# Moving batch 1's projections to the first steps of the last layer

### What is the reference?

```python
def _L1_attn_ref(x, Wq, bq, Wk, bk, Wv, bv, Wo, bo):
    b, t, d = x.shape
    def proj(W, bias):
        return (x @ W.T + bias).reshape(b, t, H, HD).transpose(0, 2, 1, 3)
    q, k, v = (proj(Wq, bq), proj(Wk, bk), proj(Wv, bv))
    cos, sin = rope_tables(t, HD, x.dtype)
    q = q * cos + rotate_half(q) * sin
    k = k * cos + rotate_half(k) * sin
    attn = jnp.einsum('bhqd,bhkd->bhqk', q, k) * scale
    attn = jax.nn.softmax(attn, axis=-1)
    out = jnp.einsum('bhqk,bhkd->bhqd', attn, v)
    return out.transpose(0, 2, 1, 3).reshape(b, t, d) @ Wo.T + bo
```

### What does the change do?

Each batch gets its own list of steps. Those of batches 2 and 3 are the steps of before; batch 1's go from 24, 25, 32, 33 and 41 to 1, 2, 9, 10 and 15. Its q rotation follows at step 3, its k rotation at step 27 (step 34 before), and the values' bias at step 17. The store of batch 1's q rows is issued after group 0's maxima are moved, that of its k rows after group 1's, as before.

```diff
-FRONT_AT = (24, 25, 32, 33, 41)
+FRONT_AT = {1: (1, 2, 9, 10, 15), 2: (88, 89, 96, 97, 105), 3: (152, 153, 160, 161, 169)}
+TURN_K_AT = {1: 27, 2: 98, 3: 162}
...
+def front_at(s):
+
+    for b in FRONT_AT:
+        if s in FRONT_AT[b]:
+            return b, FRONT_AT[b].index(s)
+    return -1, -1
...
-        if b < B and s % 64 in FRONT_AT:
+        if front_at(s)[0] > 0:
             clock += 2 * FOUR
...
-                if G % 4 == 1 and G // 4 + 1 < B:
-                    store_rows(G // 4 + 1, 0)
-                    store_rows(G // 4 + 1, 1)
+                if G in (0, 5, 9):
+                    store_rows((0, 5, 9).index(G) + 1, 0)
+                if G in (1, 5, 9):
+                    store_rows((1, 5, 9).index(G) + 1, 1)
...
-                b = s // 64 + 1
-                if b < B:
-                    if s % 64 == FRONT_AT[1] + 1:
-                        front(b, 0)
-                    if s % 64 == FRONT_AT[3] + 1:
+                b, piece = front_at(s - 2)
+                if piece == 4:
+                    values(b)
+                b, piece = front_at(s - 1)
+                if piece == 1:
+                    front(b, 0)
+                for b in TURN_K_AT:
+                    if s == TURN_K_AT[b]:
                         front(b, 1)
-                    if s % 64 == FRONT_AT[4] + 2:
-                        values(b)
...
-                b = s // 64 + 1
-                if b < B:
-                    if s % 64 in FRONT_AT[0:4]:
-                        project(b, FRONT_AT.index(s % 64))
-                    if s % 64 == FRONT_AT[4]:
-                        values(b)
+                b, piece = front_at(s)
+                if 0 <= piece < 4:
+                    project(b, piece)
+                if piece == 4:
+                    values(b)
```

More of the change, by code:

```diff
@@ L124, in first_pair @@
     for q in range(s):
-        piece, b = unit_at(q)[1], q // 64 + 1
+        piece = unit_at(q)[1]
         n += 2 * (0 <= q - LAG < STEPS) + 2 * (piece == UP) + (piece == DOWN) + (list_at(q) >= 0) + (piece == TURN)
-        n += b < B and q % 64 in FRONT_AT
+        n += front_at(q)[0] > 0
         n += q - LAG >= 67 and (q - LAG - 67) % 64 == 0
@@ L1007, in _ @@
                     keep_x_in(u)
-                b = s // 64 + 1
-                if b < B:
-                    if s % 64 in FRONT_AT[0:4]:
-                        keep_qk(b, FRONT_AT.index(s % 64))
-                    if s % 64 == FRONT_AT[4]:
-                        keep_v(b)
+                b, piece = front_at(s)
+                if 0 <= piece < 4:
+                    keep_qk(b, piece)
+                if piece == 4:
+                    keep_v(b)
                 if r >= 67 and (r - 67) % 64 == 0:
```

### Where does the old version spend its time?

The page is one execution under the profiler, slowest core; times in us unless marked ns, Lnnn a source line. Parts: engine busy times, 40 slices in busy tenths (PEclk is TensorE's granted clock), DMA queues, the critical chain, the costliest instruction groups (busy, mean ns, idle before and its releaser), DMA issues.

```text
span 1766.8 us, 21189 instructions
## 1 busy us (share of the span) xinstructions
PE 1391.8 (79%) x7736; PEld 577.6 (33%) x7736; DVE 1390.2 (79%) x2233; ACT 990.4 (56%) x1240; POOL 728.1 (41%) x433
## 2 busy tenths in 40 slices
PE   3577857867784786467898988898999988899866
PEld 2344444434443345122222323332333332332211
DVE  5699779969979999898888767778777877787711
ACT  3255635565564553004666655667556767567686
POOL 0489458749847843002410226422245422222220
PEclk8699969988997998557989989999999999999988
DMA  7345345324513422200210111321113211110120
GB/s 246 97 143 168 95 156 175 99 72 156 166 49 130 168 84 87 72 1 18 94 40 21 25 32 44 84 44 32 25 25 102 50 23 35 37 34 12 20 61 24
DMA packets 76259, 134.54 MB, mean 76 GB/s; under 512 B 10806, under 2 KB 44598, under 8 KB 76054
## 3 DMA queue, kind: packets, MB, share of 16 engines
q1 hardware_dynamic: 61564, 116.41, 21.2%
q0 software_dynamic: 14592, 16.79, 5.2%
HBM read 107.35 MB, written 32.11 MB: 79 GB/s over the span
## 4 chain that ended last, share of the span: by engine, by line
PE 39%; DVE 32%; issue 14%; ACT 11%; POOL 3%; DMA 1%; SPq 0%; DVEq 0%; POOLq 0%; ACTq 0%
DVE top L1436 11%; PE ps L1944 10%; PE ps L1922 6%; ACT big L939 6%; DVE h_ring L1094 5%; PE ps L1932 4%; PE ps L1993 3%; DVE hc_ring L1101 3%; PE ps L2003 3%; PE ps L1677 2%; PE ps L1778 2%; POOL h_ring L507 2%; DVE places L1416 1%; DVE xn_all L1060 1%; DVE dt_ L1155 1%
## 5 line engine op out<-in xcount | busy, mean ns | idle before, releaser
L1436 DVE TENSOR_REDUCE top<-ps 128x1 f32<-128x512 f32 x1024 | 646.4, 683 | 185.8 <-PE ps L1922 182.4
L939 ACT ACTIVATE big<-ps 128x1024 f32<-128x1024 f32 x512 | 493.7, 1027 | 321.6 <-PE ps L1932 319.6
L507 POOL TENSOR_TENSOR h_ring<-dtx,b_ring 128x1024 f32<-128x1024 f32 x128 | 310.9, 2441 | 83.7 <-DVE hc_ring L1101 53.0
L1922 PE MATMUL ps<-k_op,q_op 48*128 48x512 bf16 x1024 | 278.7, 412 | 80.0 <-DVE top L1436 73.3
L1094 DVE TENSOR_TENSOR_SCAN h_ring<-ps,h_ring 128x1024 f32<-128x1024 f32 x128 | 288.7, 2276 | 7.2 <-ACT ps L713 5.9
L1944 PE MATMUL ps<-big,v_grp 128*32 128x512 f32 x2048 | 287.7, 635 | 4.7 <-ACT o_T L947 4.0
L644 POOL DMA_INDIRECT acc_dram<-y_out,row x64 | 100.8, 1574 | 421.7 <-DVE y_out L1482 381.8
L1932 PE MATMUL ps<-q_op,k_op 51*128 51x512 bf16 x1024 | 206.1, 401 | 53.6 <-ACT big L939 38.5
L713 ACT ACTIVATE ps<-dt_,a_neg 128x1024 f32<-128x1024 f32 x128 | 143.8, 1128 | 132.4 <-DVE h_ring L1094 120.7
L1922 PEld LDWEIGHTS ps<-k_op,q_op 48*128 48x128 bf16 x1024 | 66.2, 94 | 394.1 <-DVE top L1436 326.3
L1677 PE MATMUL ps<-hc_ring,ident 128*128 128x512 f32 x384 | 185.2, 607 | 0.0
(11 more groups left out here) (236 smaller groups left out, 1696.0 us busy)
## 6 DMA issues: line engine op xcount, KB each, us to landing
b_ring<-b_dram SPq DMA_DIRECT2D x128, 512.0 KB, 3.8
q_op<-ops_dram SPq DMA_DIRECT2D x32, 192.0 KB, 3.6
k_op<-ops_dram SPq DMA_DIRECT2D x32, 192.0 KB, 4.5
ops_dram<-qk_parts SPq DMA_DIRECT2D x7, 768.0 KB, 3.6
w<-in_w POOLq DMA_DIRECT2D x16, 256.0 KB, 3.7
ops_dram<-qk_parts SPq DMA_DIRECT2D x7, 512.0 KB, 4.5
x_all<-in_x SPq DMA_DIRECT2D x4, 512.0 KB, 7.3
xn_all<-slots_dram SPq DMA_DIRECT2D x4, 512.0 KB, 6.1
```

The lines of the kernel that those rows point to most:

```text
L507: nc.gpsimd.tensor_tensor(h_sb[i], dtx[:, h], b_sb[i], ALU.mult).then_inc(S("bx_ready"), 1)
L939: A(big[r % 2][:, 2 * pair:2 * pair + 2].rearrange("p j c -> p (j c)"), banks(bank, 2), ACT.Exp, scale=HD ** -0.5).then_inc(S("exp_done"), 1)
L1436: V.tensor_reduce(top2[:, c, h * NBLK + k:h * NBLK + k + 1], b_, AX_X, ALU.max).then_inc(S("top_done"), 1)
L1922: M(bank("top_done", n + 1), q_op[r, o, k * P:(k + 1) * P], k_op[r, o, cols[c]], start=True, stop=True).then_inc(S("s_ps"), 1)
```

### What were the times without the change?

| | before |
|---|---|
| time, median of 3 runs | 1767.7 us |
| profiled execution, its time | 1768.61 us |
| profiled execution, span | 1766.8 us |
| TensorE busy (matmuls) | 1391.8 us, 79% |
| VectorE busy | 1390.2 us, 79% |
| ScalarE busy | 990.4 us, 56% |
| GpSimd busy | 728.1 us, 41% |
| mean granted TensorE clock | 0.903 |

### Faster or slower?

Change in run time: +1.1%.

| | before | after |
|---|---|---|
| time, median | 1767.4 us (4 runs, 1764.65 to 1769.6) | 1786.0 us (4 runs, 1779.3 to 1792.94) |
| ratio, 95% interval | | 1.0106 (1.006 to 1.0153) |
| profiled execution: time, span | 1768.61, 1766.8 us | 1789.74, 1787.9 us |
| mean granted clock there | 0.903 | 0.899 |

The kernel became 18.6 us slower.

The account below looks back on a forecast made before the run. The prediction took VectorE to bound the first steps, where batch 1's pieces go, and TensorE the later steps they leave. Sum: 1767.7 + 14 (added) - 8 (given back) = 1773.7 us, range 1762 to 1784.

Parts of the forecast that it names:

- VectorE sets the first steps, so a piece of TensorE put there is added time: Steps 1 to 15: VectorE, busy 9.69 of 10 us, sets the step; a TensorE piece delays the next scores 4.8 us.
- The pieces cost 14 us, about 3 us each, mostly at half clock: Five TensorE pieces in steps 1 to 15: 15 to 17 us at half clock, 5 at full; 14 us expected.
- The strongest way to faster: Pieces at steps 1 and 2 raise the clock to 1.00 for the other three: 8 us added, 12 back, 1763.5 us.
- The rotation on GpSimd has tens of us to spare and sets no step: Batch 1's rotation on GpSimd, in the first steps: tens of us to spare, and it sets no step.
- 8 us come back in steps 24 to 41, since TensorE bounds them: Steps 24 to 41: 12 us of TensorE removed, 5 to 10 us regained before VectorE takes over; 8 us expected.

### Why was the prediction right and wrong?

The forecast was 1773.7 us (1762 to 1784), slower; measured were 1786.0 us, slower and above the range.

**Main cause.** The change made the kernel slower by 18.6 us because steps 0 to 21, where only the first pass runs and VectorE sets the pace, grew from 86.25 to 107.0 us, and nothing came back later. About 13 us of that are GpSimd's two rotations, which follow the projections into those steps and hold up VectorE's short instructions on SBUF; about 7 us are waits for TensorE's five pieces (the four projections and the values). The rotations alone, put into the kernel before at those steps, lengthened the stage by 12.9 us and the kernel from 1765.5 to 1781.25 us; the projections and values alone, with the rotations held back to the second pass, lengthened it by 7.4 us.

Point by point:

- *VectorE sets the first steps, so a piece of TensorE put there is added time.* Right. VectorE's maxima, which never waited for TensorE there before, now waited 7.1 us for it.
- *The pieces cost 14 us, about 3 us each, mostly at half clock.* Right in kind, twice too large. The first piece of each pair took 3.71 and 3.76 us instead of 4.8; as it ended the clock rose from 0.50 to 1.00, and the next took 1.97 us. VectorE's idle times were 2.07 and 0.30 us for the pieces of steps 1 and 2, 2.34 and 0.30 for those of steps 9 and 10, and 2.10 for the values.
- *The strongest way to faster: the clock rises at steps 1 and 2 and stays up for the other three pieces, and 12 us come back.* It rose but did not stay: it was at 0.50 again from 741 us on, and the pieces of steps 9 and 15 began at 0.50. The waits came near this path's 8 us all the same; the 12 us did not come back.
- *The rotation on GpSimd has tens of us to spare and sets no step.* This is the step that failed. GpSimd has the time, but its instructions delay those of another engine. In steps 0 to 21 VectorE's 218 instructions took 96.45 us after, 82.82 before. An instruction on 128 x 32 integers that takes 0.19 us took 2.22, and ended 0.04 us behind the rotation product that ran beside it. In the rotations' old place, 829.9 to 843.7 and 856.5 to 870.2 us, VectorE did only maxima out of PSUM (0.68 us each, with or without GpSimd), so the trace of before showed no cost. The Trainium skill, SBUF — State Buffer, "Who interferes with whom", says that VectorE instructions with two SBUF inputs, or in a two-port mode, contend with GpSimd for a shared port pair, and that the later one blocks until the first has ended, while reductions never contend. The trace agrees: the 2.22 us instruction reads two SBUF tensors; one with an input in PSUM ran in 0.18 us, and the maxima in 0.68 us, beside GpSimd. Instructions with a single SBUF input were held up as well (0.29 us became 2.09); whether these were in a two-port mode no trace shows.
- *8 us come back in steps 24 to 41, since TensorE bounds them.* Wrong: 0.0 us in the profiled execution (127.20 us for steps 22 to 59 before and after). With batch 1's projections, values, copies and rotations left out of the kernel altogether it took 1764.7 us, within 0.1% of before. TensorE did bound part of those steps: the first 14 became 4.4 us shorter without the pieces (40.3 us at a mean clock of 0.95). But then the clock went to 0.50, and the next 12 steps took 45.1 us instead of 39.5. In the changed kernel it was low earlier: the first 14 steps, with the same 225 matmuls as without the pieces, took 44.1 us at 0.84. That the clock itself costs the time is shown by two kernels without the pieces but with score matmuls repeated: with 36 more the stage took 140.4 us at a mean clock of 0.83, with 72 more 127.6 us at 0.94. So the forecast missed that the clock, 1.00 in its rows, would not be 1.00 in the same steps afterwards. Why it fell is open. Even with a high clock all through, 8 us would have been too much: the shortest times measured for the three parts of the stage without the pieces and without repeated matmuls, 40.3, 40.4 and 41.7 us, make 122.4 us, 4.8 less than before (an estimate). The Trainium skill, TensorE: Matmul & The Clock Gate, "What's actually happening", says that "the default state is throttled, and activity releases the throttle"; the trace agrees for steps 0 to 21 before the change, at 0.50 with TensorE busy 55.06 of 86.25 us. It does not for the kernel with 36 repeated matmuls, where the clock stayed at 0.50 from 873 to 908 us with TensorE busy in 33.21 of these 35 us; the measurement decides.

The sum with measured terms, for the profiled execution: + 7.1 (waits for TensorE) + 13.6 (VectorE instructions held up) - 0.0 (given back) + 4.1 (steps from 60 on, same instructions) - 3.8 (stage ahead of step 0, not touched) = 21.0 us, against spans of 1787.9 - 1766.8 = 21.1 us. The 4.1 us were not followed up; the mean clock there is 0.95 against 0.96.

The forecast read the place of the cost rightly, but its word "slower" was in part luck. With the waits at their measured 7.1 us and the forecast's 8 us given back, its sum would have been 1767.7 + 7.1 - 8 = 1766.8 us, no change. It said slower because it took 7 us too much for TensorE; the kernel was slower, and above the range, because of 13 us of GpSimd that the sum left out and 8 us that did not come back.

### What carries over to other kernels?

- When work moves, follow what it triggers on other engines: a GpSimd sequence that was harmless beside reductions out of PSUM was not beside short SBUF instructions of a VectorE that sets the pace. List which instructions of the limiting engine take all their inputs from SBUF: here those with two SBUF tensors were held up, and some with one. Keep GpSimd away from them. A place in GpSimd's list doesn't hold its work back: the k rotation written behind step 27 ran at step 16.
- Work taken from TensorE need not come back: here a lower clock ate it, and adding some work again (36 matmuls) made the clock worse. Compare the granted clock in windows of the stage before and after, not only the busy time.
- "Same instructions, more busy time" in a window (218 instructions, 82.8 and 96.5 us) is the quickest sign of a held-up engine; idle time alone would have shown a third of this loss.

### What did the runs show of the hardware that was not expected?

- Of two kernels with added TensorE work the one with more was faster: 72 repeated matmuls in steps 30 to 47 took 1771.1 us, 36 took 1781.2 us, none 1764.7 us. The granted clock of the stage was 0.94, 0.83 and 0.88.
- The clock can stay at 0.50 while TensorE is busy: with the 36 matmuls it did so from 873 to 908 us, with TensorE busy in 33.21 of these 35 us.
- In a stage at clock 0.50, the clock read 1.00 as a projection of 3.71 us ended, so that it helped the piece behind it more than the piece itself; 7 us later it was 0.50 again.
- VectorE's blocked instructions are shown as busy, not as idle: an instruction on 128 x 32 integers of 0.19 us stands in the trace with 2.22 us.
